# A recommendation tower's last super block: the last tile pair's first MLP layer cut in two, one half ahead of the last gram

## The chip, the cores and the metric

One core of a Trainium2 chip. The metric is the device time of one launch in microseconds. The kernel before took 453.06 us in the median of three runs (452.02 to 455.09). The profiled execution is one further run of it, with its own time (below).

## What is computed

For each of 2048 samples there are 26 embedding rows of 128 numbers, taken from 26 tables by index, and one dense vector of 128. The 27 vectors of a sample are multiplied with each other; the 351 products above the diagonal, with the dense vector behind them, go through a small MLP.

```python
e = stack([tbl_f[ids[:, f]] for f in range(26)], axis=1)       # 2048 x 26 x 128
combined = concatenate([e, r_dense_x[:, None, :]], axis=1)     # 2048 x 27 x 128
interact = einsum('bfd,bgd->bfg', combined, combined)
z = interact[:, TRIU_I, TRIU_J]                                # 2048 x 351
h = concatenate([z, r_dense_x], axis=1)                        # 2048 x 479
h = maximum(h @ W_top1 + b_top1, 0.0)                          # 479 -> 512
h = maximum(h @ W_top2 + b_top2, 0.0)                          # 512 -> 256
y = h @ W_top3                                                 # 256 -> 1
```

## The kernel before

A tile is 128 samples, a super block two tiles (256 samples), and there are 8 super blocks (`SUPER`). Each engine runs its own program, written out by hand, and semaphores tie them together. The function `superblock` of each engine sets its order; where `ahead` is false it is the last super block, whose number `s` is 7. All of the change lies there.

Of each tile, GpSimd fetches 20 tables' rows by indirect DMA (`gather`, in three parts, each with its own semaphore). TensorE transposes them in six groups (`rows_fill(s, t, g)`) into one of two PSUM banks that are used in turn (`open_fill`), and ScalarE copies each group to `features` (`drain_rows`). Group 3 opens the second part of the gather, group 4 the third; group 5 holds the dense vector too, which ScalarE copies to `denseT`. The other six tables are looked up with one-hot matmuls one super block earlier (`lookup`); the last super block has none of that.

`gram(s, parity, t)` then makes the products of the tile's vectors: 32 instructions in 8 groups, drained by 32 small copies of ScalarE (`drain_grams`). VectorE turns the result and packs the pairs into `z` (`pack`); TensorE transposes `z` (`z_fill`); ScalarE writes its rounded part `zT_hi` (`high_z`) and VectorE the remainder `zT_lo` (`low_z`).

The MLP of a super block works on `mlpp`, two PSUM banks of four units of 256 columns. Its first layer has two pieces: `layer1_dense`, 4 plain float32 matmuls of 256 columns with the dense vector, and `layer1`, 36 matmuls in type float32r (9 for each of 4 units: three chunks of pairs, each as high x high, high x low, low x high). `relu1` of ScalarE follows, then `layer2` (8 plain float32 matmuls of 256 columns, 4 to a call), `relu2`, `layer3` (4 matmuls of one column) and `y_copy` of VectorE. Since `mlpp` serves every layer, the first layer of the last super block may only start once `y_copy` of the super block before it is done (`next_layer1`).

In the last super block of the kernel before, TensorE's order is: gram of tile 0; groups 0 and 1 of tile 1; half of layer 2 of super block 6; group 2; z of tile 0; groups 3, 4, 5; gram of tile 1; the rest of layer 2 and layer 3 of super block 6; z of tile 1; the whole first layer; layers 2 and 3. Indices of banks and counts come from the list `last_order`, which stays.

Of the kernel before, what the change touches and what calls it, by code (L numbers as in the profile page):

```python
# [21 lines left out]
def dlrm_tower(nc, dense, ids, tables, w1, b1, w2, b2, w3, out):  # L22
# [5 lines left out]
    P = 128  # L28
# [14 lines left out]
    ZC = 3  # L43
# [79 lines left out]
    with ctx:  # L123
# [182 lines left out]
        def _(pe):  # L306
# [96 lines left out]
            def layer1(it, n):  # L403
# [11 lines left out]
                if n % 2 == 1:  # L415
                    last.then_inc(h1_filled, 1)

            def layer2(u, n):
                for c in range(N1 // P):
                    if n == 0 and c % 2 == 0:  # L420

                        pe.wait_ge(h1_ready, u * 2 + c // 2 + 1)
                    last = pe.matmul(units(n), w2_sb[:, c, n * P:(n + 1) * P], h1[:, c, :],  # L423
                                     start=(c == 0), stop=(c == N1 // P - 1))
                if n == 1:
                    last.then_inc(h2_filled, 1)
# [9 lines left out]
            def next_layer1(u):  # L436

                pe.wait_ge(y_ready, u + 1)

            def superblock(s, parity):  # L440

                mlp = not (isinstance(s, int) and s == 0)
                ahead = not (isinstance(s, int) and s == SUPER - 1)
                rows_fill(s, 0, 0)
                rows_fill(s, 0, 1)
                if mlp:
                    layer1_dense(1 - parity, 0)  # L450
                rows_fill(s, 0, 2)
                if mlp:
                    layer1_dense(1 - parity, 1)
                    z_fill(s, s - 1, 1)
                rows_fill(s, 0, 3)
                rows_fill(s, 0, 4)
                if mlp:
                    layer1(s, 0)
                rows_fill(s, 0, 5)
                if mlp:  # L460
                    layer1(s, 1)
                    layer1(s, 2)
                if ahead:
                    ids_fill(s, s + 1, 0)
                if mlp:
                    layer1(s, 3)
                if ahead:
                    ids_fill(s, s + 1, 1)
                gram(s, parity, 0)
                if not ahead:  # L470
                    rows_fill(s, 1, 0)
                    rows_fill(s, 1, 1)
                    layer2(s - 1, 0)
                    rows_fill(s, 1, 2)
                    z_fill(s, s, 0)
                    for g in (3, 4, 5):
                        rows_fill(s, 1, g)
                    gram(s, parity, 1)
                    layer2(s - 1, 1)
                    layer3(s - 1)  # L480
                    z_fill(SUPER, s, 1)
                    next_layer1(s - 1)

                    layer1_dense(parity, 0)
                    layer1_dense(parity, 1)
                    for n in range(N1 // P):
                        layer1(SUPER, n)
                    layer2(s, 0)
                    layer2(s, 1)
                    layer3(s)  # L490
                    return
                lookup(s + 1, 0)
                if mlp:
                    layer2(s - 1, 0)
                ids_fill(s, s + 1, 2)
                ids_fill(s, s + 1, 3)
                if mlp:
                    layer2(s - 1, 1)
                z_fill(s, s, 0)
                lookup(s + 1, 1)  # L500
                rows_fill(s, 1, 0)
                rows_fill(s, 1, 1)
                lookup_half(s + 1, 2, 0, 0)
                rows_fill(s, 1, 2)
                rows_fill(s, 1, 3)
                lookup_half(s + 1, 2, 0, 1)
                rows_fill(s, 1, 4)
                rows_fill(s, 1, 5)
                if mlp:
                    layer3(s - 1)  # L510
                gram(s, parity, 1)
                if mlp:
                    next_layer1(s - 1)
                lookup(s + 1, 3)
# [25 lines left out]
        def _(act):  # L540
# [63 lines left out]
            def superblock(s, parity):  # L604
                mlp = not (isinstance(s, int) and s == 0)
                ahead = not (isinstance(s, int) and s == SUPER - 1)
                for g in range(3):
                    drain_rows(s, parity, 0, g)
                if mlp:
                    high_z(s, 1)  # L610
                for g in (3, 4, 5):
                    drain_rows(s, parity, 0, g)
                if mlp:
                    relu1(s - 1, 0)
                if ahead:
                    drain_ids(s, 0)
                if mlp:
                    relu1(s - 1, 1)
                if ahead:
                    drain_ids(s, 1)  # L620
                drain_grams(s, 0)
                if not ahead:
                    for g in range(3):
                        drain_rows(s, parity, 1, g)
                    high_z(s, 0)
                    for g in (3, 4, 5):
                        drain_rows(s, parity, 1, g)
                    drain_grams(s, 1)
                    relu2(s - 1)
                    return  # L630
                drain_lookup(s + 1, 1 - parity, 0)
                drain_ids(s, 2)
                drain_ids(s, 3)
                if mlp:
                    relu2(s - 1)
                high_z(s, 0)
                drain_lookup(s + 1, 1 - parity, 1)
                for g in range(len(GROUPS)):
                    drain_rows(s, parity, 1, g)
                drain_lookup(s + 1, 1 - parity, 2)  # L640
                drain_grams(s, 1)
                if ahead:
                    drain_lookup(s + 1, 1 - parity, 3)
# [35 lines left out]
        def _(dve):  # L679
# [47 lines left out]
            def y_copy(u):  # L727
                dve.wait_ge(y_filled, u + 1)
                dve.tensor_copy(y[:, bass.ds(u * 2, 2)], mlpp[:, 1, 0:2]).then_inc(y_ready, 1)

            def superblock(s):
                mlp = not (isinstance(s, int) and s == 0)
                ahead = not (isinstance(s, int) and s == SUPER - 1)
                if mlp:
                    low_z(s, s * 2, 1)
                if ahead:
                    for k in range(3):
                        build(s, s + 1, k)
                pack(s, 0)
                if ahead:  # L740
                    build(s, s + 1, 3)
                    build(s, s + 1, 4)
                low_z(s, s * 2 + 1, 0)
                if ahead:
                    build(s, s + 1, 5)
                if mlp and ahead:
                    y_copy(s - 1)
                pack(s, 1)
                if not ahead:
                    y_copy(s - 1)  # L750

            dve.memset(ident[:, :], 0.0).then_inc(zeroed, 1)
            dve.memset(h1[:, :, :], 0.0).then_inc(w1z_zeroed, 1)
# [55 lines left out]
```

## Time and profile before

| | us |
|---|---|
| median of 3 runs | 453.06 |
| profiled execution, its time | 455.21 |
| profiled execution, its span from first to last instruction | 453.4 |
| TensorE matmul busy | 375.7 (83%) |
| TensorE weight load busy | 348.8 (77%) |
| GpSimd busy | 318.7 (70%) |
| ScalarE busy | 292.1 (64%) |
| VectorE busy | 143.5 (32%) |
| granted TensorE clock, mean | 0.938 of full |

The profile is of one execution; times in it run from the first instruction. In it PE is TensorE's matmuls, PEld its weight loads (they overlap the matmuls), ACT is ScalarE, DVE VectorE, POOL GpSimd. PEclk is the granted clock of TensorE as a share of full speed: 1.00 is 2.4 GHz, 0.50 is 1.2 GHz. Numbers with an L are lines of the kernel. The types in the rows do not tell float32r from float32 in a matmul: the 36 matmuls of L413 (`layer1`) are float32r, those of L400, L423, L432 and L384 plain float32. A plain float32 matmul instruction leaves two records, each with its own weight load; a float32r matmul, and a transpose, leaves one.

### The profile page before, as it was taken

The page shows a single profiled execution, that of the slowest core. Times are in us where ns is not written, and L with a number is a line of the kernel's source. Part 1 is how long each engine was busy: PE and PEld are TensorE (multiplying, and loading weights), DVE is VectorE, ACT ScalarE, POOL GpSimd, SP SyncE. Part 2 cuts the span into 40 slices and gives each one's busy share as a digit, 9 for nine tenths or more (in the row PEclk, how much of TensorE's full clock was granted, in tenths as well). Part 3 has the DMA queues.
Part 4 walks back from the last instruction along what each step waited for, and adds up shares of the span by engine and source line. Part 5 has one row for each costly group of instructions (what it writes and reads, how often), then busy time and mean ns, then how long its engine had stood idle before and what let it go on. Part 6 is the DMA issues. An engine that isn't in the chain of part 4 may idle for free.

```text
span 453.4 us, 8105 instructions
## 1 busy us (share of the span) xinstructions
PE 375.7 (83%) x2770; PEld 348.8 (77%) x2770; DVE 143.5 (32%) x589; ACT 292.1 (64%) x763; POOL 318.7 (70%) x327
## 2 busy tenths in 40 slices
PE   1506798859999999999997999499996999596787
PEld 0506597859988998999896988499885998595676
DVE  2654055034512551155212530145210560202020
ACT  3222676848579866986695768466693848667442
POOL 5777778777777777777777777777777777777000
PEclk9966989969999999999999999889996999989689
DMA  5654211222222222221222212121212212122000
GB/s 126 195 160 127 58 43 41 61 52 60 54 59 54 60 51 60 56 56 50 59 52 59 52 46 59 52 59 46 59 52 58 53 46 59 52 54 53 11 1 1
DMA packets 18232, 27.31 MB, mean 60 GB/s; under 512 B 9176, under 2 KB 11864, under 8 KB 18213
## 3 DMA queue, kind: packets, MB, share of 16 engines
q0 software_dynamic: 10240, 20.99, 18.1%
q1 hardware_dynamic: 7973, 6.07, 4.5%
q8 instruction: 11, 0.18, 0.2%
q14 instruction: 8, 0.07, 0.0%
HBM read 27.03 MB, written 0.01 MB: 60 GB/s over the span
## 4 chain that ended last, share of the span: by engine, by line
PE 46%; POOL 19%; ACT 12%; issue 10%; DMA 8%; SPq 2%; DVE 1%; POOLq 0%; ACTq 0%
POOL rows L292 19%; PE gramp L384 15%; PE lookp L338 13%; ACT features L542 7%; PE mlpp L413 6%; DMA features<-in_tbl 5%; PE mlpp L423 4%; PE fillp L359 3%; ACT grams L542 3%; PE mlpp L400 2%; DMA rows<-in_tbl,gather_ids 2%; SPq L248 1%; DMA gather_ids<-in_ids 1%; PE fillp L320 1%; PE fillp L367 1%
## 5 line engine op out<-in xcount | busy, mean ns | idle before, releaser
L292 POOL DMA_INDIRECT rows<-in_tbl,gather_ids x320 | 318.0, 994 | 100.3 <-issue 95.7
L542 ACT ACTIVATE grams<-gramp 32x108 f32<-32x108 f32 x512 | 129.0, 252 | 17.3 <-PE gramp L384 10.0
L384 PE MATMUL gramp<-features 128*128 128x108 f32 x1024 | 126.1, 283 | 3.9 <-issue 2.1
L384 PEld LDWEIGHTS gramp<-features 128*128 128x128 f32 x1024 | 121.6, 196 | 7.7 <-issue 5.0
L542 ACT ACTIVATE features<-fillp 128x512 f32<-128x512 f32 (+1 forms) x96 | 85.5, 962 | 37.8 <-PE fillp L359 37.3
L695 DVE TENSOR_SCALAR onehot<-ids_all 125x256 fp32r<-125x256 f16 x384 | 87.1, 299 | 65.6 <-ACT ids_all L569 59.1
L359 PE MATMUL fillp<-ident,rows 128*128 128x128 f32 x336 | 55.2, 292 | 35.3 <-DMA rows<-in_tbl,gather_ids 25.5
L359 PEld LDWEIGHTS fillp<-ident,rows 128*128 128x128 f32 x336 | 39.4, 147 | 45.8 <-issue 28.9
L338 PE MATMUL lookp<-onehot,table_hi 125*128 125x256 f32 x384 | 59.7, 301 | 17.8 <-ACT features L542 17.8
L338 PEld LDWEIGHTS lookp<-onehot,table_hi 125*128 125x128 f32 x384 | 52.1, 202 | 20.0 <-issue 17.0
L706 DVE STREAM_TRANSPOSE gramsT<-grams 128x864 f32<-128x864 f32 x16 | 17.3, 1078 | 146.5 <-ACT grams L542 146.5
L338 PE MATMUL lookp<-onehot,table_lo 125*128 125x256 f32 x384 | 56.3, 291 | 0.0
L542 ACT ACTIVATE features<-lookp 128x512 f32<-128x512 f32 (+1 forms) x32 | 26.7, 836 | 45.7 <-PE lookp L338 45.6
L338 PEld LDWEIGHTS lookp<-onehot,table_lo 125*128 125x128 f32 x384 | 51.5, 199 | 0.0
L413 PE MATMUL mlpp<-zT_hi,w1z_hi 126*128 126x256 f32 x96 | 31.4, 327 | 0.0
L423 PE MATMUL mlpp<-h,w_sb 128*128 128x256 f32 x128 | 30.4, 380 | 0.1
L413 PE MATMUL mlpp<-zT_lo,w1z_hi 126*128 126x256 f32 x96 | 29.0, 302 | 0.0
L413 PE MATMUL mlpp<-zT_hi,w1z_lo 126*128 126x256 f32 x96 | 28.8, 300 | 0.0
L423 PEld LDWEIGHTS mlpp<-h,w_sb 128*128 128x128 f32 x128 | 23.1, 190 | 3.0 <-ACT h L586 0.5
L569 ACT ACTIVATE ids_all<-fillp,minus_row 128x512 f16<-128x512 f32 (+1 forms) x32 | 17.6, 576 | 7.9 <-PE fillp L320 7.9
L586 ACT ACTIVATE h<-mlpp,b_sb 128x256 f32<-128x256 f32 x32 | 13.4, 471 | 12.3 <-PE mlpp L413 11.8
L413 PEld LDWEIGHTS mlpp<-zT_hi,w1z_hi 126*128 126x128 f32 x96 | 20.7, 216 | 0.2
(38 smaller groups left out, 187.7 us busy)
## 6 DMA issues: line engine op xcount, KB each, us to landing
rows<-in_tbl,gather_ids POOLq DMA_INDIRECT x320, 2.5
features<-in_tbl SPq DMA_DIRECT2D x6, 500.0 KB
rows<-in_r_dense_x SPq DMA_DIRECT2D x16, 64.0 KB
w_sb<-in_W_top SPq DMA_DIRECT2D x1, 512.0 KB, 10.0
gather_ids<-in_ids SPq DMA_DIRECT2D x16, 13.0 KB
w1d<-in_W_top SPq DMA_DIRECT2D x1, 256.0 KB, 11.2
features<-in_ids SPq DMA_DIRECT2D x1, 208.0 KB, 2.5
h<-in_W_top SPq DMA_DIRECT2D x2, 38.0 KB
```

The costliest lines, as they stand in the source:

```text
L292: pool.indirect_dma_start(rows[:, t, SLOTS.index(f), :], None, tables[f], bass.IndirectOffsetOnAxis(ap=gather_ids[:, t, f:f + 1], axis=0)) ...
L338: last = pe.matmul(lookp[:, j * SB:(j + 1) * SB], table[:, k, c, :], onehot[:, k % HOTS, c, :], start=(half == 0 and c == 0), stop=(half = ...
L359: last = pe.transpose(fillp[bank][:, j * D:(j + 1) * D], rows[:, t, slot + j, :], ident[:, :])
L384: last = pe.matmul(gramp[g % 3][:, q * 4 * F:(q + 1) * 4 * F], quad.rearrange("d j f -> d (j f)"), quad[:, :, 0:F], start=True, stop=True)
L400: pe.matmul(units(n), w1d[:, n * P:(n + 1) * P], denseT[:, parity, :], start=(n % 2 == 0), stop=False, skip_group_check=True)
L413: last = pe.matmul(units(n), w[:, c, n * P:(n + 1) * P], zT[:, c, :], start=False, stop=(c == ZC - 1 and w is w1z_lo), skip_group_check=True)
L423: last = pe.matmul(units(n), w2_sb[:, c, n * P:(n + 1) * P], h1[:, c, :], start=(c == 0), stop=(c == N1 // P - 1))
L542: return act.activation(o, i, ACT.Copy)
L569: act.activation(ids_all[:, g].rearrange("p j c -> p (j c)")[:, 0:n], fillp[bank][:, 0:n], ACT.Identity, bias=minus_row[:, :]).then_inc(ba ...
L586: last = act.activation(h1[:, n, :], mlpp[:, half, n % 2 * SB:(n % 2 + 1) * SB], ACT.Relu, bias=b1_sb[:, n:n + 1])
L695: last = dve.tensor_scalar(onehot[:, k % HOTS, c, :], ids_all[0:RP, g, j, :], float(c), None, ALU.is_equal)
L706: dve.transpose(gramsT[:, :, :].rearrange("p g f -> p (g f)"), grams[:, :, :].rearrange("p g q -> p (g q)")).then_inc(gram_turned, 1)
```

## The change

It rewrites the order of the last super block on three engines, and splits the first layer of that super block by tile.

On TensorE all of layer 2 of super block 6 follows groups 0 and 1 of tile 1, its layer 3 follows group 3, and then, behind group 4 and ahead of group 5, come the 4 dense and 36 pair matmuls for the 128 columns of tile 0. The last gram follows group 5. Behind it stand the 4 dense matmuls of tile 1's 128 columns, the transposes of its z, and 36 pair matmuls of 128 columns. ScalarE's `relu2` of super block 6 moves from behind the last gram's copies to between the copies of groups 1 and 2. VectorE's `y_copy` moves ahead of the last pack.

```diff
+            def dense_of_tile(t, parity):
+                for n in range(N1 // P):
+                    pe.matmul(units(n)[:, t * P:(t + 1) * P], w1d[:, n * P:(n + 1) * P], denseT[:, parity, t * P:(t + 1) * P],
+                              start=(t == 0 and n % 2 == 0), stop=False, skip_group_check=True)
+
+            def pairs_of_tile(t, it):
+                wait_drained(pe, it, ("z", t))
+                for n in range(N1 // P):
+                    for c in range(ZC):
+                        for w, zT in ((w1z_hi, zT_hi), (w1z_hi, zT_lo), (w1z_lo, zT_hi)):
+                            last = pe.matmul(units(n)[:, t * P:(t + 1) * P], w[:, c, n * P:(n + 1) * P],
+                                             zT[:, c, t * P:(t + 1) * P],
+                                             start=False, stop=(c == ZC - 1 and w is w1z_lo), skip_group_check=True)
+                    if t == 1 and n % 2 == 1:
+                        last.then_inc(h1_filled, 1)
...
                     rows_fill(s, 1, 0)
                     rows_fill(s, 1, 1)
                     layer2(s - 1, 0)
+                    layer2(s - 1, 1)
                     rows_fill(s, 1, 2)
                     z_fill(s, s, 0)
-                    for g in (3, 4, 5):
-                        rows_fill(s, 1, g)
+                    rows_fill(s, 1, 3)
+                    layer3(s - 1)
+                    rows_fill(s, 1, 4)
+                    next_layer1(s - 1)
+                    dense_of_tile(0, parity)
+                    pairs_of_tile(0, s)
+                    rows_fill(s, 1, 5)
                     gram(s, parity, 1)
-                    layer2(s - 1, 1)
-                    layer3(s - 1)
+                    dense_of_tile(1, parity)
                     z_fill(SUPER, s, 1)
-                    next_layer1(s - 1)
-
-                    layer1_dense(parity, 0)
-                    layer1_dense(parity, 1)
-                    for n in range(N1 // P):
-                        layer1(SUPER, n)
+                    pairs_of_tile(1, SUPER)
                     layer2(s, 0)
...
# ScalarE, last super block
-                    for g in range(3):
-                        drain_rows(s, parity, 1, g)
+                    drain_rows(s, parity, 1, 0)
+                    drain_rows(s, parity, 1, 1)
+                    relu2(s - 1)
+                    drain_rows(s, parity, 1, 2)
...
                     drain_grams(s, 1)
-                    relu2(s - 1)
...
# VectorE, every super block
-                if mlp and ahead:
+                if mlp:
                     y_copy(s - 1)
                 pack(s, 1)
-                if not ahead:
-                    y_copy(s - 1)
```

What moves on TensorE, between group 3 of tile 1 and the last gram. First the kernel before (L359 transposes of rows, L384 gram):

```order
L359 MATMUL fillp<-ident,rows 128x128 [waits rows_gathered1_1,bank_drained0]
L359 MATMUL fillp<-ident,rows 128x128 x3
L359 MATMUL fillp<-ident,rows 128x128 [waits rows_gathered1_2,bank_drained1]
L359 MATMUL fillp<-ident,rows 128x128
L359 MATMUL fillp<-ident,rows 128x128 [waits dense_loaded1,bank_drained0]
L359 MATMUL fillp<-ident,rows 128x128 x2
L384 MATMUL gramp<-features 128x108 [waits lookup_drained,gram_drained,bank_drained0,bank_drained1]
```

The changed kernel at the same place (L449 layer 3, L421 dense part, L429 pair part, of which the first four of 36 stand here):

```order
L359 MATMUL fillp<-ident,rows 128x128 [waits rows_gathered1_1,bank_drained0]
L359 MATMUL fillp<-ident,rows 128x128 x3
L449 MATMUL mlpp<-w_sb,h 128x1 [waits h2_ready]
L449 MATMUL mlpp<-w_sb,h 128x1 x3
L359 MATMUL fillp<-ident,rows 128x128 [waits rows_gathered1_2,bank_drained1]
L359 MATMUL fillp<-ident,rows 128x128
L421 MATMUL mlpp<-denseT,w1d 128x128 [waits y_ready]
L421 MATMUL mlpp<-denseT,w1d 128x128 x3
L429 MATMUL mlpp<-zT_hi,w1z_hi 128x128 [waits bank_drained1]
L429 MATMUL mlpp<-zT_lo,w1z_hi 128x128
L429 MATMUL mlpp<-zT_hi,w1z_lo 128x128
L429 MATMUL mlpp<-zT_hi,w1z_hi 128x128
```

The 40 new instructions stand behind the wait for the third part of the gather (`rows_gathered1_2`) and ahead of group 5 and the gram.

Behind the last gram, the kernel before:

```order
L384 MATMUL gramp<-features 128x108 x3
L423 MATMUL mlpp<-h,w_sb 128x256 x4
L432 MATMUL mlpp<-w_sb,h 128x1 [waits h2_ready]
L432 MATMUL mlpp<-w_sb,h 128x1 x3
L367 MATMUL fillp<-ident,z 126x128 [waits z_packed,bank_drained1]
L367 MATMUL fillp<-ident,z 126x128 x2
L400 MATMUL mlpp<-denseT,w1d 128x256 [waits y_ready]
L400 MATMUL mlpp<-denseT,w1d 128x256 x3
L413 MATMUL mlpp<-zT_hi,w1z_hi 128x256 [waits bank_drained1]
L413 MATMUL mlpp<-zT_lo,w1z_hi 128x256
```

The changed kernel there:

```order
L384 MATMUL gramp<-features 128x108 x3
L421 MATMUL mlpp<-denseT,w1d 128x128 x4
L367 MATMUL fillp<-ident,z 126x128 [waits z_packed,bank_drained1]
L367 MATMUL fillp<-ident,z 126x128 x2
L429 MATMUL mlpp<-zT_hi,w1z_hi 128x128 [waits bank_drained1]
L429 MATMUL mlpp<-zT_lo,w1z_hi 128x128
```

The dense part stands ahead of the wait for `z_packed` now, in half the columns; the pair part has as many instructions as before (36), of 128 columns.

## Rows read from the trace of the kernel before

**Rows 1.** The page: the chain that ended last, shares of the span by engine.
```profile
PE 46%; POOL 19%; ACT 12%; issue 10%; DMA 8%; SPq 2%; DVE 1%; POOLq 0%; ACTq 0%
```

**Rows 2.** The chain of waits at the end: start us, us, what.
```profile
418.95 2.58 DMA rows<-in_tbl,gather_ids
421.66 0.68 PE fillp L359 x2
...
435.25 1.09 DVE gramsT L706
...
437.53 0.52 PE fillp L367 x3
438.05 3.27 PE mlpp L400 x8
441.32 4.24 PE mlpp L413 x36
445.59 0.85 ACT h L586 x2
```

**Rows 3.** Timeline behind the last gram: start, us, instruction, count, idle before it.
```profile
433.05 1.91 PE L423 MATMUL mlpp<-h,w_sb 128*128 128x256 f32 x8
436.13 1.05 PE L432 MATMUL mlpp<-w_sb,h 128*128 128x1 f32 x8 [1.18 <-ACT h L593]
438.61 0.56 DVE L723 TENSOR_TENSOR zT_lo<-fillp,zT_hi 126x384 fp32r<-126x384 f32 x1 [1.16 <-ACT zT_hi L542]
440.76 0.78 PE L413 MATMUL mlpp<-zT_hi,w1z_hi 126*128 126x256 f32 x1
```

**Rows 4.** Timeline ahead of the last gram.
```profile
411.70 1.07 PE L359 MATMUL fillp<-ident,rows 128*128 128x128 f32 x8 [1.05 <-DMA rows<-in_tbl,gather_ids]
412.61 1.89 PE L423 MATMUL mlpp<-h,w_sb 128*128 128x256 f32 x8
416.36 0.56 DVE L723 TENSOR_TENSOR zT_lo<-fillp,zT_hi 126x384 fp32r<-126x384 f32 x1 [1.53 <-ACT zT_hi L542]
416.69 0.63 PE L359 MATMUL fillp<-ident,rows 128*128 128x128 f32 x4 [1.20 <-DMA rows<-in_tbl,gather_ids]
421.66 1.30 PE L359 MATMUL fillp<-ident,rows 128*128 128x128 f32 x5 [4.34 <-DMA rows<-in_tbl,gather_ids]
423.61 0.30 ACT L542 ACTIVATE denseT<-fillp 128x128 f32<-128x128 f32 x1
```

**Rows 5.** Timeline: float32r matmuls of 256 columns, at half clock, then at full.
```profile
397.54 0.42 PE L413 MATMUL mlpp<-zT_lo,w1z_hi 126*128 126x256 f32 x1
397.75 0.41 PE L413 MATMUL mlpp<-zT_hi,w1z_lo 126*128 126x256 f32 x1
...
400.53 0.28 PE L413 MATMUL mlpp<-zT_hi,w1z_hi 126*128 126x256 f32 x1
...
402.88 0.28 PE L413 MATMUL mlpp<-zT_hi,w1z_lo 126*128 126x256 f32 x1
```

**Rows 6.** The page: layer 2 of all super blocks, busy us, mean ns of a record.
```profile
L423 PE MATMUL mlpp<-h,w_sb 128*128 128x256 f32 x128 | 30.4, 380 | 0.1
```

**Rows 7.** Stretches of 1 us: us, busy PE, PEld, DVE, ACT, POOL, PEclk, DMA share, GB/s.
```profile
421.00:422.00 1.00, 0.34 (x2) 0.37 (x3) 0.00 (x0) 0.00 (x0) 0.00 (x0) 0.50 0.00 0
427.00:428.00 1.00, 1.00 (x7) 1.00 (x7) 0.00 (x0) 0.40 (x2) 0.00 (x0) 0.58 0.00 0
438.00:439.00 1.00, 1.00 (x5) 0.77 (x4) 0.39 (x1) 0.49 (x1) 0.00 (x0) 0.54 0.06 16
441.00:442.00 1.00, 1.00 (x8) 0.91 (x8) 0.00 (x0) 0.00 (x0) 0.00 (x0) 0.76 0.00 0
```

**Rows 8.** Timeline: both grams of the last super block, and tile 0's turn.
```profile
403.00 7.64 PE L384 MATMUL gramp<-features 128*128 128x108 f32 x64
412.69 1.08 DVE L706 STREAM_TRANSPOSE gramsT<-grams 128x864 f32<-128x864 f32 x1 [20.21 <-ACT grams L542]
424.02 9.19 PE L384 MATMUL gramp<-features 128*128 128x108 f32 x64 [1.05 <-issue]
```

## The prediction, made before the changed kernel was run

> **What bounds the kernel now.** I read the page's chain first: TensorE holds 46% of the chain that ended last, GpSimd 19% [rows 1]. The change touches the last 42 us alone, so the rest of the argument is read there. The chain of waits of that stretch shows one serial line [rows 2]: the last gather lands, group 4 is transposed, the last gram runs, ScalarE's copies of it end when VectorE starts to turn it at 435.25, z is transposed at 437.53, then come the dense part (to 441.32), the pair part (to 445.59, when the relu starts), layers 2 and 3. Everything from the landing at 421.53 (418.95 + 2.58) to the end is on the path. So there are two questions: how much work is put into the line between 421.5 and the gram, and how much is taken out behind it.
>
> **What is hidden and stays hidden.** Layers 2 and 3 of super block 6 lie in the wait for the last z now: layer 2's second half from 433.05 for 1.91, layer 3 at 436.13 for 1.05 [rows 3], while z is transposed at 437.53 [rows 2]. Taking them out of there gives nothing. In the new place they still have cover: TensorE did 8 records of layer 2 in 1.89 us from 412.61 [rows 4]; all 16 last to 412.61 + 2 x 1.89 = 416.4. It then has group 2, z of tile 0, group 3 and layer 3, about 0.6 + 0.5 + 0.6 + 1.05 by the same groups, and between them ScalarE's relu2 (0.85, as the two relus of [rows 2]), the copy of group 2 and zT_hi, which I put at 0.5 to 1 us each. I estimate layer 3's end at 420 to 420.5. TensorE sat idle for 4.34 us until 421.66 [rows 4], so this fits with about 1 us to spare; if it is late, the path pays the excess. The low part of z, ready at 416.92 before (416.36 + 0.56), comes some 2.5 us later, still ahead of 421.5. Moving relu2 and the y copy costs nothing for the same reason: ScalarE and VectorE wait for the gather there too.
>
> **What is put into the line.** The 40 instructions stand behind the wait for the third part of the gather, so they fill none of that idle time. Group 4's two transposes start at 421.66; the next instruction can start near 422.1.
>
> Prices. A float32r matmul of 256 columns comes every 0.21 us at 1.2 GHz (397.54 to 397.75) and every 0.1175 us at 2.4 GHz (20 steps from 400.53 to 402.88) [rows 5]. No row shows one of 128 columns. The nearest by width are the transposes, one record each of 128 columns of four-byte data: 8 in 1.07 us at full clock, 0.113 apart once the last one's own 0.28 (as in rows 5) is taken off; 5 in 1.30 at half clock, some 0.23 apart [rows 4]. Matmuls of one column with 128x128 weights come no faster: 8 records in 1.05 us, 0.11 apart [rows 3]. So at this width loading the weights sets the pace, and halving the columns gives nothing. I take 0.1175 and 0.215 for 128 columns, the same as for 256. The lower bound is half of that, as if columns alone counted, 0.059 and 0.107. The upper bound is that float32r loses its speed when narrow and costs what plain float32 does: two records an instruction, layer 2's 8 records in 1.89 us [rows 4] of which the last one's own 0.38 [rows 6] is taken off, 0.216 a record of 256 columns; so 0.216 for a whole instruction of 128 columns, 0.43 at half clock.
>
> The dense part of tile 0: 8 records, half of the 3.27 us that 256 columns took at half clock [rows 2], 1.7 us, to 423.8. Before, the clock had fallen to half by 421 and came back at about 427.8, 3.8 us after the gram's unbroken run began at 424.02; behind the z it fell at 438 and came back at about 441.5 [rows 7, 8]. Now TensorE is busy without a break from 421.66, and 3.7 us later is 425.4. So 7 pair matmuls run at 0.215 and 29 at 0.1175 (3.4 us): end at 428.8. Group 5 at full clock takes about 0.45, then 1.06 us pass for ScalarE's copies as before (from 421.66 + 1.30 to 424.02, [rows 4, 8]). **The gram starts at 430.3, 6.3 us later.**
>
> **What that gives back.** The gram now runs at full clock: from gram start to VectorE's turn took 9.69 us at full clock (403.00 to 412.69 [rows 8]) and 11.23 in the last one (424.02 to 435.25 [rows 2]), 1.55 us more. **Ahead of z: +6.3 - 1.55 = +4.7.**
>
> **Behind the gram**, in the times of before: zT_lo is ready at 438.61 + 0.56 = 439.17 [rows 3]. The dense part, which held TensorE until 440.76, is now done while z is awaited (0.9 us at full clock, under a cover of 4 us; if that cover went, the 0.9 would be paid), so the pair part starts at 439.2. It has 36 matmuls as before. With the clock 3.7 us after that start, 442.9, 17 run at 0.215 and 19 take 2.2: end at 445.1 against 445.59. **-0.5.** The relus, layers 2 and 3, the y copy and the store stay.
>
> Sum: +4.7 - 0.5 = **+4.2 us**. The profiled execution's own time, 455.21 (its span of 453.4 and 1.8 around it), would become 459.4. It was 2.15 us above the median of the runs, so I put the difference on the median: **453.06 + 4.2 = 457.3 us**.
>
> The clock moves this sum. If TensorE's shorter wait (about 1 us instead of 4.34) keeps it up at 421.66, the insertion costs 0.9 + 4.2, the gram starts at 428.7, and ahead of z stand +3.1; with it up behind the gram too the pairs end at 439.2 + 4.2 = 443.4, -2.2: together +0.9. If it comes back only at 427.8 as before, 19 matmuls go at half clock, the gram starts at 431.3: +5.7, and -0.3 behind: +5.4. So 454.0 to 458.5.
>
> **Rivals.**
>
> *Narrow float32r costs what plain float32 does.* Place: both runs of 36. For it: the fast rate is seen at 256 columns only, and plain float32 of the same width takes 0.43 an instruction against 0.1175, a factor of 3.7, so TensorE has a slow way for such data. Against it: no row shows a fall with width. Time: from 423.8, 3.7 matmuls at 0.43 and 32.3 at 0.216, to 432.4; gram at 433.9, +9.9 - 1.55 = +8.3; behind it 8.6 at 0.43 and 27.4 at 0.216 from 439.2, to 448.8, +3.2. Sum +11.5: **464.6 us**, up to 466.5 with a late clock. The Trainium skill, FP8 and Floating Point Precision, section TensorE Precision Notes, says that true float32 takes four passes through the array, and that the reduced form reads four bytes and truncates; by this the fast form would be one pass at any width and this rival would fall. The trace's factor of 3.7 agrees with four passes against one, at 256 columns.
>
> *The cost follows the columns, and the kernel is faster.* Place: the same two runs, at 0.059 and 0.107 a matmul. With the clock as in my case, tile 0's pairs end at 426.6, the gram starts at 428.1, +4.1 - 1.55 = +2.6; tile 1's take 3.9 us from 439.2, to 443.1, -2.5: +0.1. With the clock up throughout +1.1 and -4.3, **-3.2**. So 449.9 to 453.2, taken as 451.5. It decides below about 0.105 us a matmul if the clock stays up (+0.9 at 0.1175, -3.2 at 0.059), and only at 0.058 if it falls. For it: the columns behind z are halved. Against it: the one-column rows at 0.11 [rows 3]. The Trainium skill, TensorE: Matmul & The Clock Gate, section Back-to-back issue gap, gives N/2.4 + 2.5 ns for an isolated gap, 56 ns at 128 columns, and about 81 ns in a stream of weight load and matmul pairs; as an estimate from that page, 36 at 81 ns are 2.9 us where I have 4.2. The trace disagrees with both for four-byte weights: its transposes are 113 ns apart.
>
> *The idle time is used after all.* Were the 40 instructions to run in the wait before 421.5, only the gain would be left. Their order excludes it: they stand behind that wait.
>
> **Chances.** My case 0.52, the plain-float32 rate 0.40 (no row of narrow float32r rules it out), cost by columns 0.08. A change of 1%, 4.5 us, is about what a measurement of this kernel can tell from none. Slower by over 1%: the second case whole and two fifths of mine, whose centre lies just below that bound, 0.40 + 0.21 = 0.61. Within 1%: the rest of mine and most of the third, 0.37. Faster by over 1%: 0.02. The range, 454 to 466, runs from the low end of my case to the second case nearly whole; my case's own range is 454.0 to 458.5.
>
> **What the profile after would show.** The pair part of tile 0 in 36 records (72 would be the second case), their spacing at full clock (0.12, 0.22 or 0.06), the last gram's start 8.8 us after the last gather landed instead of 2.5 (12.4 in the second case), the gram in about 7.6 us instead of 9.19, and no TensorE work between its dense part and the last z. The prediction is wrong if layer 3 or the y copy comes after the landing of the gather, or if the spacing is not 0.12.

## The result: 467.02 us, slower, and one microsecond above the range

The changed kernel took 467.02 us in the median of four runs (464.13 to 470.3), the kernel before 454.07 beside it (452.02 to 455.84). The ratio is 1.0289, with a 95% interval of 1.0189 to 1.0389. I had forecast 457.3 us and a range of 454 to 466. The sign was right; the loss is 13 us where I had worked out 4.2. Some executions of one kernel take over 1.5% longer than its fastest: times and ratios below leave them out, and of the two profiles of that kind, those of no_first and fill_behind, only the first stretch of no_first is read.

The profiled execution took 464.13 us, with a span of 462.3. The page of it, the chain that ended last:

```profile
PE 42%; POOL 25%; issue 12%; ACT 11%; DMA 7%; SPq 2%; DVE 1%; POOLq 0%; ACTq 0%
```

TensorE's share of the whole chain fell (46% in [rows 1]) though the kernel got slower. The share is taken over the whole span, and most of that lies ahead of the change, so it tells nothing of it. The end is what to look at. The chain of waits there (start us, us, what):

```profile
415.03 2.54 DMA rows<-in_tbl,gather_ids
417.71 0.66 PE fillp L359 x2
418.37 1.71 PE mlpp L421 x8
420.07 7.57 PE mlpp L429 x36
427.64 0.66 PE fillp L359 x3
...
440.59 1.09 DVE gramsT L724
...
442.88 0.53 PE fillp L367 x3
...
444.57 7.94 PE mlpp L429 x36
452.51 5.76 PE mlpp L440 x16
458.30 0.47 ACT h L610
```

This is to be read beside [rows 2]. Between group 4 and group 5 now stand 1.71 us of dense and 7.57 us of pair matmuls. Behind z the pair part takes 7.94 us, where before L413 ended 6.4 us after zT_lo, and layer 2 (L440) takes 5.76.

The last gather landed at 417.57 here and at 421.53 before. That 4 us came ahead of everything the change touches, and over the thirteen profiles of this study the last gather was issued anywhere from 415.0 to 424.3. So profiles are best compared from the landing on. The path has five stretches (us): the landing to the gram's start; the gram's start to VectorE's turn; the turn to the end of zT_lo; from there to the start of the second pair of relus of layer 1; and from there to the end of the y copy.

| | landing to gram | gram to turn | turn to zT_lo | zT_lo to relu | relu to end of y | sum |
|---|---|---|---|---|---|---|
| before | 2.5 | 11.2 | 3.9 | 6.4 | 5.9 | 30.0 |
| forecast | 8.8 | 9.7 | 3.9 | 5.9 | 5.9 | 34.2 |
| changed | 11.8 | 11.2 | 3.9 | 8.0 | 7.9 | 42.9 |

The sum grew by 12.9 us, and the medians by 467.02 - 454.07 = 12.95. That they agree so closely is luck: the ratio's interval reaches from 8.6 to 17.7 us. The forecast missed four stretches by 3.0, 1.5, 2.1 and 2.0 us, all in one direction.

One view shows why. Stretches of 1 us of the changed kernel (us, busy PE, PEld, DVE, ACT, POOL, then PEclk):

```profile
421.00:422.00 1.00, 1.00 (x7) 1.00 (x6) 0.00 (x0) 0.00 (x0) 0.00 (x0) 0.50 0.00 0
426.00:427.00 1.00, 1.00 (x6) 1.00 (x6) 0.00 (x0) 0.00 (x0) 0.00 (x0) 0.50 0.00 0
432.00:433.00 1.00, 1.00 (x7) 1.00 (x6) 0.00 (x0) 0.50 (x2) 0.00 (x0) 0.50 0.00 0
433.00:434.00 1.00, 1.00 (x11) 1.00 (x11) 0.00 (x0) 0.85 (x4) 0.00 (x0) 0.99 0.00 0
...
451.00:452.00 1.00, 1.00 (x7) 1.00 (x7) 0.00 (x0) 0.00 (x0) 0.00 (x0) 0.50 0.00 0
456.00:457.00 1.00, 1.00 (x4) 0.81 (x3) 0.00 (x0) 0.00 (x0) 0.00 (x0) 0.54 0.00 0
457.00:458.00 1.00, 1.00 (x6) 0.76 (x4) 0.00 (x0) 0.00 (x0) 0.00 (x0) 1.00 0.00 0
```

The clock is at 1.2 GHz from 416 to 433 and from 443.3 to 456.9. TensorE's busy share is full from 417.7 to 428.3 and from 444.6 on, and still the clock does not come back until the gram has run for 3.7 us, and layer 2 for 4.6. The timeline shows two of the narrow matmuls (128 columns), and the gram behind them:

```profile
423.18 0.41 PE L429 MATMUL mlpp<-zT_lo,w1z_hi 126*128 126x128 f32 x1
...
423.39 0.41 PE L429 MATMUL mlpp<-zT_hi,w1z_lo 126*128 126x128 f32 x1
...
429.36 9.19 PE L384 MATMUL gramp<-features 128*128 128x108 f32 x64 [1.05 <-issue]
```

They are 0.21 us apart, one record each, as the wide ones (256 columns) were at half clock [rows 5]. The gram takes 9.19 us, as in [rows 8], and not 7.64.

### The profile page after: what moved, and what is told of

It reads as the page before. It is cut to its first block, busy times and chain, and to the rows that moved or that the text cites. A ratio compares the mean times of both kernels' runs of the same rounds, so it can differ in the third digit from the quotient of the medians.

```text
span 462.3 us, 8193 instructions
## 1 busy us (share of the span) xinstructions
PE 384.8 (83%) x2814; PEld 358.5 (78%) x2814; DVE 144.6 (31%) x589; ACT 291.9 (63%) x763; POOL 316.1 (68%) x327
## 4 chain that ended last, share of the span: by engine, by line
PE 42%; POOL 25%; issue 12%; ACT 11%; DMA 7%; SPq 2%; DVE 1%; POOLq 0%; ACTq 0%
POOL rows L292 25%; PE gramp L384 13%; PE lookp L338 11%; ACT features L559 6%; DMA features<-in_tbl 5%; PE mlpp L440 4%; PE mlpp L413 4%; PE mlpp L429 3%; ACT grams L559 3%; PE fillp L359 3%; PE mlpp L400 1%; SPq L248 1%; DMA rows<-in_tbl,gather_ids 1%; DMA gather_ids<-in_ids 1%; PE fillp L367 1%
## 5 line engine op out<-in xcount | busy, mean ns | idle before, releaser
L384 PE MATMUL gramp<-features 128*128 128x108 f32 x1024 | 124.7, 281 | 3.9 <-issue 2.1
L384 PEld LDWEIGHTS gramp<-features 128*128 128x128 f32 x1024 | 120.1, 194 | 7.9 <-issue 5.0
L359 PE MATMUL fillp<-ident,rows 128*128 128x128 f32 x336 | 55.9, 294 | 31.2 <-DMA rows<-in_tbl,gather_ids 20.4
L338 PE MATMUL lookp<-onehot,table_hi 125*128 125x256 f32 x384 | 58.3, 296 | 18.6 <-ACT features L559 18.6
L359 PEld LDWEIGHTS fillp<-ident,rows 128*128 128x128 f32 x336 | 39.6, 148 | 41.5 <-issue 25.3
L440 PE MATMUL mlpp<-h,w_sb 128*128 128x256 f32 x128 | 32.3, 401 | 0.0
L440 PEld LDWEIGHTS mlpp<-h,w_sb 128*128 128x128 f32 x128 | 24.9, 204 | 3.3
L413 PE MATMUL mlpp<-zT_hi,w1z_hi 126*128 126x256 f32 x84 | 27.4, 326 | 0.0
L413 PE MATMUL mlpp<-zT_lo,w1z_hi 126*128 126x256 f32 x84 | 25.3, 301 | 0.0
L413 PE MATMUL mlpp<-zT_hi,w1z_lo 126*128 126x256 f32 x84 | 25.1, 299 | 0.0
L320 PE MATMUL fillp<-ids_rows,ident 128*128 128x256 f16 x48 | 10.0, 293 | 10.5 <-ACT ids_all L586 7.7
```

Of the source, the lines that this page charges most:

```text
L338: last = pe.matmul(lookp[:, j * SB:(j + 1) * SB], table[:, k, c, :], onehot[:, k % HOTS, c, :], start=(half == 0 and c == 0), stop=(half = ...
L359: last = pe.transpose(fillp[bank][:, j * D:(j + 1) * D], rows[:, t, slot + j, :], ident[:, :])
L384: last = pe.matmul(gramp[g % 3][:, q * 4 * F:(q + 1) * 4 * F], quad.rearrange("d j f -> d (j f)"), quad[:, :, 0:F], start=True, stop=True)
L413: last = pe.matmul(units(n), w[:, c, n * P:(n + 1) * P], zT[:, c, :], start=False, stop=(c == ZC - 1 and w is w1z_lo), skip_group_check=True)
```

## The experiments

Three theories stood. **Clock**: the narrow float32r matmuls keep the pace of the wide ones, but with them the clock does not come back as it did with the wide ones. **Wait**: the clock stays low because of the waits ahead of both runs. **Rate**: 0.21 us is the narrow matmul's pace at full clock, and the record of the clock misleads.

### All pair matmuls in 256 columns: wide_both

```diff
-                            last = pe.matmul(units(n)[:, t * P:(t + 1) * P], w[:, c, n * P:(n + 1) * P],
-                                             zT[:, c, t * P:(t + 1) * P],
+                            cols = slice(0, SB) if t in (0, 1) else slice(t * P, (t + 1) * P)
+                            last = pe.matmul(units(n)[:, cols], w[:, c, n * P:(n + 1) * P],
+                                             zT[:, c, cols],
```

> The changed kernel with its 72 pair matmuls in 256 columns instead of 128 (same count, same places; the extra columns add stale products to the other tile's sums, so the outputs of the last super block mean nothing). In the changed kernel's trace the narrow matmuls come 0.2135 us apart at a granted clock of 0.50, and the clock stays there for their whole run, for 12 us ahead of and into the gram and 12 us behind z. Clock theory: narrow float32r matmuls keep the pace of the weight loads, 0.21 at half clock as the wide ones do, but do not bring the clock back; wide ones do, within about 4 us. Then: gram starts 8.8 us after the last gather lands (11.8 in the changed kernel, 2.5 before), gram to VectorE's turn 9.7 (11.2), zT_lo to the relu 5.9 (8.0), total about 458 us, 9 less than the changed kernel with twice the columns. Rival, the wait theory: the clock stays low because of the waits ahead of both runs, whatever the columns; then 467 and all four stretches as they are. Rival, the rate theory: the record of the clock misleads and 0.21 is the slow rate of narrow float32r at full clock; then the wide ones come 0.12 apart from the first on, gram start 7.6 after the landing.

Measured: 459.71 us, ratio to before 1.0142 (1.0022 to 1.0262), 7.3 us less than the changed kernel's median, with twice the columns in the same 72 instructions. The five stretches of the path are 8.6, 9.7, 3.9, 7.3 and 5.9. Slices of 1 us, and the timeline:

```profile
423.00:424.00 1.00, 1.00 (x7) 1.00 (x6) 0.00 (x0) 0.00 (x0) 0.00 (x0) 0.50 0.00 0
424.00:425.00 1.00, 1.00 (x7) 1.00 (x6) 0.00 (x0) 0.00 (x0) 0.00 (x0) 0.60 0.00 0
425.00:426.00 1.00, 1.00 (x11) 1.00 (x10) 0.00 (x0) 0.00 (x0) 0.00 (x0) 1.00 0.00 0
...
448.00:449.00 1.00, 1.00 (x8) 1.00 (x8) 0.00 (x0) 0.00 (x0) 0.00 (x0) 0.65 0.00 0
```
```profile
421.60 0.56 PE L430 MATMUL mlpp<-zT_hi,w1z_hi 126*128 126x256 f32 x1
...
428.91 7.70 PE L384 MATMUL gramp<-features 128*128 128x108 f32 x64 [1.05 <-issue]
...
442.61 0.58 PE L430 MATMUL mlpp<-zT_hi,w1z_hi 126*128 126x256 f32 x1 [1.17 <-DVE zT_lo L742]
```

The clock comes back inside both wide runs, 3.2 us after the first began and 6.1 us after the second, and the gram is at full clock. TensorE's waits ahead of the two runs were 2.2 and 3.4 us, against 2.3 and 3.4 in the changed kernel, so the wait theory falls. The first three stretches came out near the expectation (8.6 for 8.8, the other two as written). The first owes something to luck: in this execution the clock fell only at 421.4, 1 us after group 4's transposes had begun. The fourth stretch was 7.3 and not 5.9, because the clock returned after 6.1 us there. The delay is not fixed: my 3.7 us was a mean of too few cases.

### One of the two runs wide: wide_first and wide_second

The same edit with `t in (0,)`, and with `t in (1,)`.

> Tile 0's pair matmuls alone in 256 columns, tile 1's in 128 as in the changed kernel (outputs of the last super block mean nothing). Clock theory: gram start 8.8 us after the landing, gram at full clock (9.7 us to the turn), behind z as in the changed kernel (8.0 and 7.9 us): 8.4 us above the kernel before, about 462.5. Wait theory: 467.

> Tile 1's pair matmuls alone in 256 columns, tile 0's in 128 (outputs of the last super block mean nothing). Clock theory: ahead of the gram as in the changed kernel (11.8 us, gram 11.2 to the turn), zT_lo to the relu 5.9 instead of 8.0, relu to the y copy 5.9 instead of 7.9: 8.8 us above the kernel before, about 463. Wait theory: 467.

Measured: 461.02 (1.0183, 1.0048 to 1.0318), stretches 9.2, 9.7, 3.9, 8.0, 8.1; and 464.78 us (1.025, 1.0118 to 1.0381), stretches 11.8, 11.2, 3.9, 7.1, 5.9. Each wide run mends its own side and leaves the other as it was, though by less than I expected (9.2 for 8.8 ahead of the gram, 7.1 for 5.9 behind z). In wide_first the clock returned during tile 0's wide matmuls (first row) and was still low at the end of tile 1's narrow ones (second row):

```profile
424.00:425.00 1.00, 1.00 (x9) 1.00 (x9) 0.00 (x0) 0.00 (x0) 0.00 (x0) 0.85 0.00 0
...
449.00:450.00 1.00, 1.00 (x7) 1.00 (x6) 0.00 (x0) 0.00 (x0) 0.00 (x0) 0.50 0.00 0
```

In wide_second it was low at the end of tile 0's narrow ones and returned during tile 1's wide ones:

```profile
431.00:432.00 1.00, 1.00 (x6) 1.00 (x6) 0.00 (x0) 0.00 (x0) 0.00 (x0) 0.50 0.00 0
...
454.00:455.00 1.00, 1.00 (x6) 1.00 (x6) 0.00 (x0) 0.41 (x2) 0.00 (x0) 0.50 0.00 0
455.00:456.00 1.00, 1.00 (x11) 1.00 (x10) 0.00 (x0) 0.00 (x0) 0.00 (x0) 1.00 0.00 0
```

The profiles of this study can be counted together. Runs of 36 wide pair matmuls that began at half clock saw it return each time, after 3.2 and 6.1 us (wide_both), 2.9 (wide_first), 5.7 (wide_second), 4.0 (order_only) and 5.7 (fill_ahead). Runs of 36 narrow ones at half clock took 7.6 to 7.9 us, and in none of the five did it return: two in the changed kernel, one each in wide_first, wide_second and in_wait.

### Tile 0's pairs left out: no_first

```diff
                     rows_fill(s, 1, 4)
                     next_layer1(s - 1)
-                    dense_of_tile(0, parity)
-                    pairs_of_tile(0, s)
                     rows_fill(s, 1, 5)
                     gram(s, parity, 1)
+                    dense_of_tile(0, parity)
                     dense_of_tile(1, parity)
```

> The changed kernel without tile 0's 36 pair matmuls, its 4 dense ones moved behind the gram (tile 0's first layer lacks the pairs, so the output is not the reference's). It measures the insertion alone. Both theories: gram start 2.5 us after the landing again, so at least 9.3 us less than the changed kernel, about 457.7; zT_lo to the relu 8.0 and the layers behind it 7.9 as there. If 467 less this is above 9.3, the insertion costs something beyond its own place.

Measured: 456.25 us, ratio 1.0077 (1.0015 to 1.0139). The first stretch of its profile is 2.5 us again. Ahead of the gram, then, nothing but the insertion costs: 11.8 - 2.5 = 9.3 us, and it is gone with it. The medians put the kernel 10.8 us under the changed one, the ratios 2.1%, some 9.6 us; with the width of their intervals neither can be told from 9.3.

### Tile 0's pairs in the wait ahead of the gather: in_wait

```diff
                     layer3(s - 1)
-                    rows_fill(s, 1, 4)
                     next_layer1(s - 1)
                     dense_of_tile(0, parity)
                     pairs_of_tile(0, s)
+                    rows_fill(s, 1, 4)
                     rows_fill(s, 1, 5)
```

> Tile 0's dense and pair matmuls stand ahead of group 4, so ahead of the wait for the last gather, instead of behind it. It starts them near full clock, which shows the pace of narrow float32r there: 0.11 us if the weight load sets it (my price of 0.1175), 0.21 if the rate falls with width. In the changed kernel TensorE waited 2.3 us there, so about 2 us of the 9.4 go into the wait: gram start about 9.5 to 10 us after the landing (11.8 in the changed kernel) with the clock low for most of it, and 5.7 if the clock stays up. Behind the gram as in the changed kernel. About 465; 461 if the clock stays up.

Measured: 459.75 us, ratio 1.0154 (1.0077 to 1.0232). Of its timeline the third and the last of tile 0's 36 narrow matmuls and the start of the gram, then two slices of 1 us from there and one from tile 1's narrow run behind z:

```profile
418.50 0.28 PE L429 MATMUL mlpp<-zT_hi,w1z_lo 126*128 126x128 f32 x1
...
422.18 0.28 PE L429 MATMUL mlpp<-zT_hi,w1z_lo 126*128 126x128 f32 x1
...
424.18 1.00 PE L384 MATMUL gramp<-features 128*128 128x108 f32 x7 [1.15 <-ACT features L559]
```
```profile
418.00:419.00 1.00, 1.00 (x12) 1.00 (x11) 0.00 (x0) 0.00 (x0) 0.00 (x0) 1.00 0.25 66
421.00:422.00 1.00, 1.00 (x12) 1.00 (x10) 0.00 (x0) 0.00 (x0) 0.00 (x0) 1.00 0.00 0
...
445.00:446.00 1.00, 1.00 (x7) 1.00 (x6) 0.00 (x0) 0.00 (x0) 0.00 (x0) 0.50 0.00 0
```

(422.18 - 418.50) / 33 = 0.112 us apart at 2.4 GHz. The rate theory falls: narrow float32r is no slower than wide at full clock either (0.1175 in [rows 5]), and hardly faster. The clock stayed up through this run. The last gather was issued at 416.61, so it landed near 419.2, and the gram started 5.0 us later, against 5.7 expected for a clock that stays up. Behind z the narrow run was at half clock again (zT_lo to the relus 8.0 us). So even here, where tile 0's part starts 1.8 us ahead of the landing and runs at full clock, the path pays 5.0 - 2.5 = 2.5 us for it ahead of the gram.

### Tile 0's pairs behind the gram: behind_gram

The 36 matmuls of tile 0 and all dense ones stand between the last gram and `z_fill`, in the wait for z.

> All dense matmuls and tile 0's narrow pair matmuls stand behind the last gram, in the wait for the last z; tile 1's behind z. The clock is full there when they begin. Clock theory: 0.11 us apart at full clock at first, about 4 us if the clock holds, so z's transposes come 1.5 us late and zT_lo is ready 5.6 us after the turn (3.9); tile 1's 36 then take 4 us with the clock up, 7.7 with it down. Gram start 2.5 after the landing. Total between 454 (clock up) and 459 (clock falls in the narrow run). Rate theory: 0.21 apart at full clock too, 7.7 us, zT_lo 9.2 after the turn, 462.

Measured: 455.92 us, ratio 1.0028 (0.9969 to 1.0088). The second and the last of tile 0's narrow matmuls, and slices of 2 us:

```profile
434.50 0.28 PE L429 MATMUL mlpp<-zT_lo,w1z_hi 126*128 126x128 f32 x1
...
438.30 0.28 PE L429 MATMUL mlpp<-zT_hi,w1z_lo 126*128 126x128 f32 x1
```
```profile
440.00:442.00 2.00, 1.90 (x17) 1.90 (x18) 0.05 (x1) 0.00 (x0) 0.00 (x0) 1.00 0.00 0
442.00:444.00 2.00, 2.00 (x12) 2.00 (x12) 0.00 (x0) 0.84 (x2) 0.00 (x0) 0.54 0.00 0
444.00:446.00 2.00, 2.00 (x12) 2.00 (x11) 0.00 (x0) 0.00 (x0) 0.00 (x0) 0.50 0.00 0
```

Here the clock was full while tile 0's ran (0.112 us apart). It fell at about 442, some 2 us into tile 1's unbroken narrow run, and stayed down. TensorE had waited 1.2 us for z just before that run (438.9 to 440.1), so the fall cannot be put down to the narrow matmuls alone; in split_filled, below, that wait is filled and tile 1's narrow run keeps the clock. zT_lo was ready 5.4 us after the turn (5.6 expected, 3.9 before), since tile 0's pairs push z's transposes back by 1.5 us. Hidden behind the gram the split costs little, and gains nothing.

### No split: order_only

All dense matmuls (256 columns) directly behind the last gram, the 36 wide pair matmuls behind z; layers 2 and 3 of super block 6 early, as in the changed kernel.

> The changed kernel without the split: layers 2 and 3 of super block 6 are early, all dense matmuls (256 columns) directly behind the last gram, the 36 pair matmuls in 256 columns behind z, as before. Clock theory: 2.5, 11.2, 3.9 us as before, zT_lo to the relu 5.9 instead of 6.4, the rest as before: 0.5 us faster than before at best, no measurable difference. Rival: the longer quiet behind the gram costs more clock than the 1.6 us earlier start gives, 1 to 2 us slower than before.

Measured: 454.02 us, ratio 1.0038 (0.9994 to 1.0081). The reordering without the split changes nothing that can be measured. In this profile the gram began at half clock as before, and the clock returned later in it:

```profile
421.80 10.51 PE L384 MATMUL gramp<-features 128*128 128x108 f32 x64 [1.05 <-issue]
```

That is 10.51 us against 9.19 in [rows 8], for the same matmuls: the clock came back 6.6 us after the start (at 428.4) in place of 3.8. One execution alone does not show this scatter.

### The waits filled: filled, fill_ahead, fill_behind

Fifty matmuls of 256 columns whose results nobody reads are put into TensorE's waits. The edit stands against order_only:

```diff
+            def filler(count):
+                for _ in range(count):
+                    pe.matmul(lookp[:, 0:SB], w1z_hi[:, 0, 0:P], w1z_hi[:, 1, 0:SB], start=True, stop=True)
...
                     z_fill(s, s, 0)
+                    filler(6)
                     rows_fill(s, 1, 3)
                     layer3(s - 1)
+                    filler(16)
                     rows_fill(s, 1, 4)
...
                     layer1_dense(parity, 1)
+                    filler(20)
                     z_fill(SUPER, s, 1)
+                    filler(8)
                     for n in range(N1 // P):
                         layer1(SUPER, n)
```

> As order_only, with 50 further float32r matmuls of 256 columns on weights that nobody reads, in TensorE's waits: 6 and 16 ahead of the last gather's landing, 20 and 8 around z's transposes. If wide matmuls keep the clock up, the gram takes 9.7 us to the turn (11.2), gram start is 2.2 after the landing, zT_lo to the relu takes 4.4 (6.4), layers behind as before: 3.5 to 4 us faster than before, 0.8%. If the clock has nothing to do with it, the filling costs what it delays, 0 to 1 us slower than order_only.

Measured: **450.4 us** in the median of twelve runs, ratio to before 0.9956 (0.9917 to 0.9994), and 3.6 us under order_only. The gram of its timeline, and the clock ahead of it, in it and behind z (slices of 2 us):

```profile
422.44 7.71 PE L384 MATMUL gramp<-features 128*128 128x108 f32 x64 [1.16 <-ACT features L567]
```
```profile
420.00:422.00 2.00, 1.19 (x9) 0.78 (x8) 0.00 (x0) 1.01 (x2) 0.00 (x0) 1.00 0.00 0
424.00:426.00 2.00, 2.00 (x20) 2.00 (x20) 0.00 (x0) 1.89 (x8) 0.00 (x0) 1.00 0.06 12
438.00:440.00 2.00, 2.00 (x20) 2.00 (x19) 0.00 (x0) 0.84 (x2) 0.00 (x0) 1.00 0.00 0
```

The clock is full from ahead of the landing to the end of the y copy. Gram to turn is 9.75 us and zT_lo to the relus 4.5, as expected. From the issue of the last gather to the end of the y copy the profile has 28.6 us, against 32.6 before and 33.3 in order_only. That is the 4 us forecast. The times show less: by the ratio the gain over before is 0.4%, 2 us, where 0.8% was expected, and its interval only just leaves out no gain at all.

> order_only with the 22 filling matmuls ahead of the landing alone. Expected of it: the gram 9.7 us to the turn instead of 12.3 in order_only's profile (11.2 before), behind z as in order_only: 1.5 to 2.5 us less than order_only, 452.

> order_only with the 28 filling matmuls around z's transposes alone. Expected of it: the gram as in order_only, zT_lo to the relu 4.4 instead of 6.1: 1.7 us less than order_only, 452.5. With fill_ahead it should add up to what filled gained over order_only.

Measured: fill_ahead 454.92 us, ratio 0.9992 (0.9956 to 1.0028); fill_behind 454.4 us, 0.9973 (0.9938 to 1.0007), both beside a before of 455.8. In fill_ahead's profile the gram takes 9.75 us to the turn, and from the last gather's issue to the end of y there are 31.3 us, 2.0 less than order_only. By the ratios the halves gain 0.5% and 0.65% over order_only, some 2.1 and 3.0 us, where 1.5 to 2.5 and 1.7 were expected. Together that would be 1.1%, and filled gained 0.8%; the intervals are too wide to call this a difference. Neither half is told apart from before by itself; both together are, barely.

### The changed kernel with its waits filled: split_filled

The split and all places as in the changed kernel, with the same filling matmuls (6, 16, 24 and 8).

> The changed kernel, split and places as they are, with 54 further float32r matmuls of 256 columns that nobody reads in TensorE's waits: 6 and 16 ahead of the last gather's landing, 24 and 8 around z's transposes. It gives the split a full clock. If the clock is the whole of what I missed, the branch of the prediction with the clock up comes true: tile 0's pairs 0.11 apart, gram start 7.1 us after the landing (11.8 in the changed kernel), 9.7 to the turn (11.2), zT_lo to the relu 4.3 (8.0), layers behind as before: about 1 us above the kernel before, 454, 12 us less than the changed kernel. If the narrow run lets the clock fall by itself, zT_lo to the relu and the gram keep part of the loss, 457 to 460.

Measured: 458.34 us, ratio to before 1.0102 (1.0037 to 1.0168), beside a before of 455.8; against the changed kernel's ratio of 1.0289 that is 1.8% less. Its timeline (the second and the last of tile 0's narrow matmuls, 34 steps, 0.112 us apart) and slices of 2 us, one from each narrow run:

```profile
423.57 0.27 PE L429 MATMUL mlpp<-zT_lo,w1z_hi 126*128 126x128 f32 x1
...
427.37 0.28 PE L429 MATMUL mlpp<-zT_hi,w1z_lo 126*128 126x128 f32 x1
```
```profile
424.00:426.00 2.00, 2.00 (x20) 2.00 (x20) 0.00 (x0) 0.00 (x0) 0.00 (x0) 1.00 0.04 8
444.00:446.00 2.00, 2.00 (x20) 2.00 (x20) 0.00 (x0) 0.84 (x2) 0.00 (x0) 1.00 0.00 0
```

The stretches are 6.8, 9.7, 3.9, 4.3, 5.9, in sum 30.7: 0.7 above before and 12.2 under the changed kernel. That is the branch of the prediction in which the clock stays up (+0.9), close to each of its terms. The times say more than 0.7: the ratio's interval is 1.7 to 7.7 us above before. Four executions and one profile do not settle where the rest lies. It may be ahead of the landing, where the profiles scatter by 9 us, or in executions that ran otherwise than the profiled one, the fastest of the four (456.65); it stays open. The profile shows what the clock cost within the changed stretches, and no more.

## Why the prediction was wrong, step by step

- **What is on the path, what is hidden.** Right. The landing to the end of y is one chain. Layer 3 of super block 6 ended at 415.45 and the y copy at 415.64, 1.9 us ahead of the landing (I had about 1 us to spare), and taking both out of the wait for z gave nothing (order_only).
- **Where the insertion lies.** Right: behind the wait for the third part, wholly on the path. The dense part took 1.7 us as priced.
- **The price of a narrow matmul.** Right at both clocks. I took 0.1175 and 0.215; the runs show 0.112 and 0.2135. That is the pace of matmuls of one column with 128x128 weights (0.111 to 0.112 at full clock), so the columns do not set it; that loading the weights does is my reading of that. The Trainium skill (FP8 and Floating Point Precision, TensorE Precision Notes) gives true float32 four passes and says of the reduced form that it reads four bytes and truncates. From this I had inferred one pass for float32r at any width, and one record an instruction at either width agrees. The rival *narrow float32r costs what plain float32 does* falls: 0.112 at full clock, not 0.216, and one record, not two. Its 464.6 was nearer to the result than mine, but by a cost that is not there. *The cost follows the columns* falls too. The Trainium skill (TensorE: Matmul & The Clock Gate, Back-to-back issue gap) gives 81 ns for a stream at 128 columns; these four-byte weights did not reach it in any run (112 ns).
- **The clock's return: the step that failed.** I wrote: "Now TensorE is busy without a break from 421.66, and 3.7 us later is 425.4", and the same behind z. I read the return off stretches full of wide matmuls and of the gram, and carried it to narrow ones by busy share alone. TensorE was busy without a break for 10.6 us ahead of the gram (417.71 to 428.3: transposes, 8 dense records and the 36 narrow matmuls) and with 36 narrow matmuls for 7.9 us behind z, and the clock did not return in either. That is the whole of the miss: 3.0 us in the insertion (29 matmuls and group 5 at half clock), 1.5 in the gram, whose gain never came, 2.1 in the pair part behind z, 2.0 in layer 2, which inherited the half clock and of which I had said that it stays. 4.2 + 8.7 = 12.9. wide_both shows that the width makes the difference, since there the same 72 instructions in 256 columns had the clock back; split_filled shows that in the profile, with the clock restored, the rest of the sum stands. Why the width matters is not shown: no run separates it from anything else that goes with it.
- **The range.** My late-clock branch let the clock return at 427.8 at the latest, 6.1 us into an unbroken run. Behind z that branch has -0.3 without a working; wide_both, where the clock took 6.1 us there, reads 7.3 - 6.4 = +0.9. No branch let the clock stay away. With layer 2 at half clock as well, such a branch reads +12.9, 466, so the upper end would have stood higher.

## What to carry to other kernels

Where the time of a matmul does not fall with its columns, as with these float32r ones between 256 and 128, halving the columns buys nothing and doubles the number of instructions, so such a layer is worth splitting only for what a wait hides. In the changed kernel a busy share of 1.00 did not bring the clock back. So do not infer its return from the busy share: look in the trace for a stretch with the same shape of matmul at half clock, and price the case that it never returns, along with all that runs behind. Where TensorE waits near a serial end, wide matmuls that nobody reads can keep the clock up; here 50 of them made the reordered kernel 3.6 us faster than it was without them, and 0.4% faster than the kernel before.

## What the runs showed of the hardware

- Unbroken work at 1.2 GHz in matmuls of 128 columns, 36 float32r ones in 7.6 us with 1.7 us of dense ones ahead, and 36 in 7.9 us, ended with the granted clock still at 1.2 GHz (changed kernel). In runs of 256 columns at the same 0.2135 us an instruction, with the same weights, it was back at 2.4 GHz after 3.2 and 6.1 us (wide_both), and after 2.9 to 5.7 in four more. In the gram (plain float32, 108 columns, two records an instruction) it was back 3.7 us after the start, in order_only 6.6. So the delay of the return is not fixed. The Trainium skill, TensorE: Matmul & The Clock Gate, section Why this matters for your kernels, advises to keep TensorE continuously busy to get to the full clock; by the trace's busy share (1.00) it was, and the clock stayed at 1.2 GHz; the measurement decides.
- Narrow matmuls that began at 2.4 GHz kept it for 4 to 5 us (in_wait, and tile 0's in behind_gram), and in split_filled for both runs of 4 us. In behind_gram it fell 2 us into tile 1's run, 3.2 us after a wait of 1.2 us had begun. Whether a longer narrow run without a wait loses it was not tried.
- With weights of four bytes, 128x128 or 126x128, matmul records come every 0.109 to 0.114 us at 2.4 GHz, with 1, 108 or 128 columns, and every 0.2135 at 1.2 GHz, with 108 or 128; the wide float32r ones of 256 columns take 0.1175 and 0.2135.
